# Graph layer and attention: key-weight product placed between the tables and the second gather, one-hot tiles made on GpSimd, unread products in the second gather

**Trace summary.** One profiled execution on the slowest core, in us unless ns is written; L12 is line 12 of the kernel. 1 busy time (PEld: TensorE's weight loads), 2 busy tenths in 40 slices (PEclk: granted clock), 3 DMA queues, 4 the chain that ended last, 5 costly groups with the idle time before them and its releaser, 6 DMA issues.

```text
span 2163.9 us, 34254 instructions
## 1 busy us (share of the span) xinstructions
PE 2032.2 (94%) x12526; PEld 1899.5 (88%) x12526; DVE 1293.5 (60%) x2391; ACT 701.2 (32%) x1011; POOL 954.1 (44%) x893
## 2 busy tenths in 40 slices
PE   6898997776799999999999999999999999999997
PEld 5776675345699999999999999999999999999995
DVE  5884665655455656655556565555565655556565
ACT  2111332432233333333333333333333333333342
POOL 2443444760244544444445444444454444444434
PEclk9999998575899999999999999999999999999999
DMA  4445665861121121111111211121112111211121
GB/s 149 156 169 177 235 241 179 270 190 51 48 82 63 63 85 77 66 62 70 73 62 62 91 71 66 62 78 65 62 62 98 66 64 62 81 62 62 44 87 44
DMA packets 52072, 208.66 MB, mean 96 GB/s; under 512 B 6284, under 2 KB 10412, under 8 KB 36914
## 3 DMA queue, kind: packets, MB, share of 16 engines
q1 hardware_dynamic: 38738, 164.42, 21.0%
q0 software_dynamic: 13280, 43.53, 6.5%
HBM read 184.83 MB, written 23.09 MB: 96 GB/s over the span
## 4 chain that ended last, share of the span: by engine, by line
PE 81%; DVE 6%; DMA 4%; issue 4%; POOL 3%; ACT 2%; SPq 0%; DVEq 0%; POOLq 0%; ACTq 0%
PE ps L1179 23%; PE ps L1181 23%; PE ps L1180 23%; PE ps L1374 5%; DMA msg<-h_table,row_i 3%; PE ps L1427 3%; POOL tile_val L499 2%; PE ps L1244 1%; ACT wr_h L590 1%; DVE msg_l L776 1%; PE ps L1245 1%; DVE wr_l L776 1%; DMA wr_raw<-in_w_rel_t 1%; ACT msg_h L590 0%; DVE ht_l L776 0%
## 5 line engine op out<-in xcount | busy, mean ns | idle before, releaser
L1179 PE MATMUL ps<-z_h,w_h 128*128 128x314 f32 x2048 | 641.2, 313 | 3.8 <-DVE acc L1036 3.8
L1181 PE MATMUL ps<-z_h,w_l 128*128 128x314 f32 x2048 | 630.1, 308 | 0.0
L1180 PE MATMUL ps<-z_l,w_h 128*128 128x314 f32 x2048 | 627.6, 306 | 0.0
L525 POOL TENSOR_TENSOR w_l<-w_raw,w_h 128x512 fp32r<-128x512 f32 x256 | 335.0, 1336 | 224.2 <-ACT w_h L590 219.9
L1179 PEld LDWEIGHTS ps<-z_h,w_h 128*128 128x128 f32 x2048 | 386.5, 189 | 5.8 <-DVE acc L1036 3.9
L1180 PEld LDWEIGHTS ps<-z_l,w_h 128*128 128x128 f32 x2048 | 387.4, 189 | 0.2
L1181 PEld LDWEIGHTS ps<-z_h,w_l 128*128 128x128 f32 x2048 | 385.8, 188 | 0.0
L552 POOL TENSOR_TENSOR prob<-prob,srec 125x400 f32<-125x400 f32 x160 | 136.6, 853 | 486.8 <-DVE srec L1059 486.8
L1036 DVE TENSOR_TENSOR acc<-acc,ps 128x314 f32<-128x314 f32 x512 | 239.3, 478 | 124.6 <-PE ps L1181 124.5
L685 ACT ACTIVATE prob<-prob 125x400 f32<-125x400 f32 x160 | 86.0, 538 | 528.3 <-DVE prob L1055 528.3
L569 POOL TENSOR_TENSOR zacc<-zacc,zsq 128x628 f32<-128x628 f32 x128 | 197.4, 1542 | 134.7 <-ACT zsq L710 134.7
(11 more groups left out here) (225 smaller groups left out, 3435.9 us busy)
## 6 DMA issues: line engine op xcount, KB each, us to landing
w_raw<-in_wz_w SPq DMA_DIRECT2D x64, 1024.0 KB, 4.8
wq_raw<-in_wq_t SPq DMA_DIRECT2D x32, 1024.0 KB, 6.7
h_table<-hout SPq DMA_DIRECT2D x80, 250.0 KB
wr_raw<-in_w_rel_t SPq DMA_DIRECT2D x17, 1024.0 KB, 9.0
brow<-bqk_rows SPq DMA_DIRECT2D x32, 195.3 KB
wkv<-in_w_kv SPq DMA_DIRECT2D x4, 1024.0 KB
brel<-in_b_rel SPq DMA_DIRECT2D x16, 250.0 KB
msg<-h_table,row_i POOLq DMA_INDIRECT x166, 5.4
```

The source lines that it names most:

```text
L525: pool.tensor_tensor(w1_l[f][:, h, :], w1_raw[:, h, :], w1_h[f][:, h, :].bitcast(F32), ALU.subtract).then_inc(S["w1_lo"], 1)
L1179: pe.matmul(dst, lh, rh, start=start, stop=False)
L1180: pe.matmul(dst, lh, rl, start=False, stop=False)
L1181: return pe.matmul(dst, ll, rh, start=False, stop=stop)
```

**Timings so far.**

| what | before |
|---|---|
| time, median of 3 runs | 2164.38 us (2163.29 to 2165.07) |
| profiled execution, its own time | 2165.67 us |
| its span | 2163.9 us |
| mean granted clock of TensorE | 0.957 of full speed |
| PE busy | 2032.2 us (94%) |
| DVE busy | 1293.5 us (60%) |
| ACT busy | 701.2 us (32%) |
| POOL busy | 954.1 us (44%) |

**Computes.**

```python
def gnn(input, heads, tails, rel, W_self, b_self, W_rel, b_rel):      # N = 625, E = 10000, D = 512, R = 8
    h_self = input @ W_self.T + b_self
    H_all = einsum('rod,nd->rno', W_rel, input) + b_rel[:, None, :]   # 16 tables
    msg_to_heads = H_all[rel, tails]
    msg_to_tails = H_all[rel + R, heads]
    agg = segment_sum(msg_to_heads, heads, N) + segment_sum(msg_to_tails, tails, N)
    return relu(h_self + agg)

def ffn(x, ...):                                                      # G = 8, H = 16, L = 100, D = 512
    xn = l2norm(x) * gamma_norm
    q = (xn @ Wq_w + Wq_b).reshape(b, s, G, H, 128)
    kv = xn @ Wkv_w + Wkv_b
    k, v = kv[..., :G * 128], kv[..., G * 128:]
    w = silu(k @ aw1_w + aw1_b) @ aw2_w + aw2_b
    w = (softmax(w, -1) / s + softmax(w, -2) / L) / 2
    kc, vc = einsum('bsd,bsl->bld', k, w), einsum('bsd,bsl->bld', v, w)
    att = softmax(q kc / sqrt(128))                                   # by group and head
    z = (att vc).reshape(b, s, G * H * 128)
    h1 = silu((l2norm(z) * wz_g1) @ wz_w1 + wz_b1)
    return silu((l2norm(h1) * wz_g2) @ wz_w2 + wz_b2)

x = x + gnn(layernorm(x), src, dst, edge_type_8, ...)
return x + ffn(layernorm(x)[None], ...)[0]
```

**Modification.** The one-hot tiles: `tile_hot` is gone from DVE, and POOL makes each `tile_val` by ten instructions that compare and multiply. The self table's blocks 2, 3 and 4 come first and do not wait for `unpacked`; blocks 0 and 1 follow. `keys_weights` runs once between the tables and the second gather instead of within it; its weights `wkt` load at table 4, into the space of `wq_raw0` and `w1_raw`, whose loads, with that of `wkv`, move behind most of the gather. Block numbers of tiles are read eight at a time. Each tile of the second gather gets two products in front whose result nobody reads.

```diff
--- before.py
+++ after.py
@@ -97,8 +97,11 @@
     ones = whole.put("ones", [128, 128])
     ones_r = whole.put("ones_r", [1, RB], F32R)
     colc = whole.put("colc", [128, C_END])
+    raw_at = whole.at
     wq_raw0 = whole.put("wq_raw0", [128, HU, D])
     w1_raw = whole.put("w1_raw", [128, HU, FH])
+    wkt = Shelf(raw_at).put("wkt", [128, G, D])
+    assert whole.at - raw_at == 4 * G * D
     kf = whole.put("kf", [128, G, L])
     vc_h = whole.put("vc_h", [L, G, DK], F32R)
     vc_l = whole.put("vc_l", [L, G, DK], F32R)
@@ -137,7 +140,6 @@
     wr_l = graph.put("wr_l", [128, 2, KB, D], F32R)
     late = Shelf(wr_at)
     wkv = late.put("wkv", [128, KB, 2 * G * DK])
-    wkt = late.put("wkt", [128, G, D])
     assert late.at <= graph.at
 
     msg_at = graph.at
@@ -173,7 +175,6 @@
     base_m = early.put("base_m", [EP, 2, NB])
     tb = [early.put(f"tb{i}", [1, MC]) for i in range(2)]
     lane_hot = early.put("lane_hot", [EP, SK, SB, MP], F32R)
-    tile_hot = early.put("tile_hot", [EP, SK, SB, MC])
     tile_val = early.put("tile_val", [EP, SK, SB, 2, MC], F32R)
     sorted_i = early.put("sorted_i", [MP, MC], I32)
     rel_i = early.put("rel_i", [MP, MC], I32)
@@ -249,7 +250,7 @@
     S = {n: sem(n) for n in (
         "edges_in", "cols_in", "consts", "pad_zero", "dve", "ln_var", "ln_sd", "rows_ready", "rows_t", "xn_hi",
         "xn_lo", "xg_ready", "wr_hi", "wr_lo", "table_mm", "hout_ready", "edge_cols", "blocks_ready",
-        "val_step", "vals_ready", "cs_mm", "cs_ready", "rank_mm", "hots_ready", "vals_hot", "sort_mm", "unpacked",
+        "val_step", "vals_ready", "cs_mm", "cs_ready", "rank_mm", "pos_ready", "hots_ready", "vals_hot", "sort_mm", "unpacked",
         "bself_in", "bself_hi", "bself_lo", "hot_ready", "msg_hi", "msg_lo", "seg_mm", "agg_mm", "x1_ready", "x1_saved",
         "lm_in", "kv_in", "a1_mm", "a1_hi", "a1_lo", "c1_ready", "hid_mm", "hid_ready", "wt_mm", "wt_ready",
         "wt2_max", "wt2_exp", "wt2_ready", "wt_t", "w_sh", "w_exp", "w_ready", "lm_mm", "lm_ev", "ct_ready",
@@ -282,7 +283,7 @@
 
     SORT_AT = [2 * NB + 1 + q * (6 * NB - 1) // SQ for q in range(SQ)]
     TILES_AT = [8 * NB + 1 + t // 2 if t < 2 * (8 * NB - 1) else 2 * R * NB - 1 for t in range(MD)]
-    KEYS_AT = MD + MD // 2
+    RL = 8
 
     def over_units(eng, step):
 
@@ -356,10 +357,8 @@
                     .then_inc(h_saved[j % 2][b], 16)
             if j + 2 < R2:
                 load_brel(j + 2, j % 2)
-            if j == 3:
-                sp.dma_start(wq_raw0[:, :, :].rearrange("p h d -> p (h d)"), wq_t[0]).then_inc(wq_in[0], 16)
-            if j == 5:
-                sp.dma_start(w1_raw[:, :, :].rearrange("p h d -> p (h d)"), wz_w1[0, 0]).then_inc(S["w1_in"], 16)
+            if j == 4:
+                sp.dma_start(wkt[:, :, :], wk_t).then_inc(S["lm_in"], 16)
             if j == 6:
                 sp.dma_start(a1w[:, :, :], aw1).then_inc(S["lm_in"], 16)
                 sp.dma_start(a2w[:, :], aw2).then_inc(S["lm_in"], 16)
@@ -367,12 +366,12 @@
                 sp.dma_start(rowc[:, 1:2], aw2_b).then_inc(S["lm_in"], 16)
 
         sp.wait_ge(S["table_mm"], NB * (R2 + 1))
-        for g in range(G):
-            sp.wait_ge(S["seg_mm"], MD + 2 * (g + 1))
-            sp.dma_start(wkt[:, g, :], wk_t[:, g, :]).then_inc(S["lm_in"], 16)
+        sp.wait_ge(S["a1_mm"], 1)
+        sp.wait_ge(S["seg_mm"], 2 * MD - MR)
         for kb in range(KB):
-            sp.wait_ge(S["seg_mm"], MD + 2 * G + 8 * (kb + 1))
             sp.dma_start(wkv[:, kb, :], w_kv[:, kb, :]).then_inc(S["kv_in"], 16)
+        sp.dma_start(wq_raw0[:, :, :].rearrange("p h d -> p (h d)"), wq_t[0]).then_inc(wq_in[0], 16)
+        sp.dma_start(w1_raw[:, :, :].rearrange("p h d -> p (h d)"), wz_w1[0, 0]).then_inc(S["w1_in"], 16)
 
         sp.wait_ge(S["agg_mm"], NB)
         sp.dma_start(bvb[:, :], b_v.to_broadcast([L, G * DK])).then_inc(S["kv_in"], 16)
@@ -493,13 +492,16 @@
         pool.wait_ge(S["vals_ready"], 3)
         for q in range(SQ):
             k = q % SK
-            pool.wait_ge(S["hots_ready"], 2 * (q + 1))
+            if q == 0:
+                pool.wait_ge(S["pos_ready"], 1)
             if q >= SK:
                 pool.wait_ge(S["sort_mm"], q + 1 - SK)
-            pool.tensor_tensor(tile_val[:, k, :, :, :],
-                               tile_hot[:, k, :, :].unsqueeze(2).to_broadcast([EP, SB, 2, MC]),
-                               vals[:, q * SB:(q + 1) * SB, :].unsqueeze(3).to_broadcast([EP, SB, 2, MC]),
-                               ALU.mult).then_inc(S["vals_hot"], 1)
+            for c in range(SB):
+                for a in range(2):
+                    e = q * SB + c
+                    ins = pool.tensor_scalar(tile_val[:, k, c, a, :], tile_no[:, :], tile_of[:, e:e + 1],
+                                             vals[:, e, a:a + 1], ALU.is_equal, ALU.mult)
+            ins.then_inc(S["vals_hot"], 1)
 
 
         pool.wait_ge(S["unpacked"], 2)
@@ -633,10 +635,9 @@
             for t in range(MD):
                 if i > SELF and TILES_AT[t] // NB == table_no(i):
                     split_msg(t)
+        hi_a1()
         for t in range(MD, 2 * MD):
             split_msg(t)
-            if t == KEYS_AT + MR:
-                hi_a1()
 
 
         act.wait_ge(S["ln_var"], 2)
@@ -823,9 +824,6 @@
 
                 dve.wait_ge(S["sort_mm"], q + 1 - SK)
             part = slice(q * SB, (q + 1) * SB)
-            dve.tensor_tensor(tile_hot[:, k, :, :], spread(tile_of[:, part], [EP, SB, MC]),
-                              tile_no[:, :].unsqueeze(1).to_broadcast([EP, SB, MC]), ALU.is_equal)\
-                .then_inc(S["hots_ready"], 1)
             dve.tensor_tensor(lane_hot[:, k, :, :], spread(lane_of[:, part], [EP, SB, MP]),
                               lane_no[:, :].unsqueeze(1).to_broadcast([EP, SB, MP]), ALU.is_equal)\
                 .then_inc(S["hots_ready"], 1)
@@ -889,6 +887,7 @@
         link(dve.tensor_copy(tile_of[:, :], pos_tile[:, :]))
         link(dve.scalar_tensor_tensor(out=lane_of[:, :], in0=tile_of[:, :], scalar=-float(MP), in1=pos[:, :],
                                       op0=ALU.mult, op1=ALU.add))
+        dve.nop().then_inc(S["pos_ready"], 1)
         split_wr(2)
         for n in range(NB + 1, 2 * NB):
             drain(n)
@@ -915,10 +914,9 @@
             lo(a1_l[:, :, :], ps[:, 7, 0:KB * L].rearrange("p (k l) -> p k l", k=KB), a1_h[:, :, :], "a1_lo")
             dve.tensor_tensor(c1[:, :], ps[0:L, 6, 0:1], rowc[:, 0:1], ALU.add).then_inc(S["c1_ready"], 1)
 
+        lo_a1()
         for t in range(MD, 2 * MD):
             split_msg(t)
-            if t == KEYS_AT + MR:
-                lo_a1()
 
 
         for b in range(NB):
@@ -1216,6 +1214,7 @@
         def sort(q):
 
             d, s, k = q // SN, q % SN, q % SK
+            pe.wait_ge(S["hots_ready"], q + 1)
             pe.wait_ge(S["vals_hot"], q + 1)
             for c in range(SB):
                 mm = pe.matmul(ps[:, d, 0:2 * MC], lane_hot[:, k, c, :],
@@ -1236,23 +1235,33 @@
                 tile_block[0:1, d, n:n + count], engines=[mybir.EngineType.PE], min_val=0, max_val=NB - 1,
                 skip_runtime_bounds_check_because="the block is a sum of NB - 1 comparisons")[1]
 
+        def keep_busy():
+
+            for _ in range(2):
+                pe.matmul(ps[0:RB, 5, :], xn_h[:, 0, 0:RB], xn_h[:, 0, 0:D], start=True, stop=True)
+
         def segment(t, block_of):
             k = t % MR
+            if t >= MD:
+                keep_busy()
             pe.wait_ge(S["hot_ready"], t + 1)
             pe.wait_ge(S["msg_lo"], t + 1)
             dst = ps[0:RB, bass.ds(block_of, 1), :].rearrange("p b d -> p (b d)")
             pe.matmul(dst, hot[:, k, 0:RB], msg_h[:, k, :], start=False, stop=False)
             pe.matmul(dst, hot[:, k, 0:RB], msg_l[:, k, :], start=False, stop=False).then_inc(S["seg_mm"], 1)
 
+        block_regs = {}
+
         def segments(ts):
-            if ts:
-                blocks = tile_blocks(ts[0] // MD, ts[0] % MD, len(ts))
-                for t, block_of in zip(ts, blocks):
-                    segment(t, block_of)
+            for t in ts:
+                d, n = t // MD, t % MD
+                if n % RL == 0:
+                    block_regs[d] = tile_blocks(d, n, min(RL, MD - n))
+                segment(t, block_regs[d][n % RL])
 
         def keys_weights():
 
-            pe.wait_ge(S["lm_in"], 16 * (4 + G))
+            pe.wait_ge(S["lm_in"], 16 * 5)
             pe.wait_ge(S["cols_in"], 16)
             pe.wait_ge(S["hout_ready"], NB * R2)
             for kb in range(KB):
@@ -1269,8 +1278,9 @@
             pe.wait_ge(S["wr_lo"], i + 1)
             if i == SELF:
 
-                pe.wait_ge(S["unpacked"], 2)
-                for b in range(NB):
+                for b in (2, 3, 4, 0, 1):
+                    if b == 0:
+                        pe.wait_ge(S["unpacked"], 2)
                     block_mm(i, b, ps[0:RB, b, :], False).then_inc(S["table_mm"], 1)
```

(6 more changed lines are left out.)

**Estimate beforehand.** It took PE to bound the table building (busy 103.6 of 113.0 us) and the matmul engine the unchanged unit loop. 4 us lost, 8 and 4 won gave 8 us less, 2156 us, range 2143 to 2188.

**After the run.** Slower: a run takes 4.4% more time than it did.

The changed kernel takes 2259.76 us (median of 4 runs, 2254.35 to 2263.77) against 2163.84 us (2162.51 to 2165.07): 1.0442 of the time before, 95% interval 1.0415 to 1.0469. It is 96 us slower.

The account below looks back on a forecast made before the run.

Parts of the forecast that it names:

- the price of the small POOL instructions: Sorts, tables 2 to 7: ten small POOL instructions per `tile_val` take about 2.4 to 2.6 us, from a 258 ns row.
- The forecast's own way to the other side: Sorts: small POOL instructions cost 0.35 us, a step 4.7, sorts end some 38 us later, 2190 us; slower 0.34.
- 3.7 against 3.5 us a step: Sorts: a step takes 3.7 us against 3.5 now; over 32 steps some 4 us lost, instead of 9 us won.
- Instead of one instruction of 840 columns, ten of 84: Sorts: each `tile_val` made with ten small POOL instructions instead of one, about 2.4 to 2.6 us against 1.62 us.
- POOL loses 1.2 us a step to DVE: Sorts: POOL still loses `lane_hot`, about 0.8 us, and a share of the weight splits, about 0.4 us.
- DVE's relief: Sorts: the change deletes `tile_hot` on DVE, 37.5 us.
- 8 us won behind the last sort: Behind the last sort: three blocks cover PE's wait for the unpacking, 6.4 us and about 2 us of clock.
- 4 us won in the second gather: Second gather: key-weight product done ahead, under the first tiles' latency; part given back, 4 us won.
- The stall of 6.65 us: Second gather: POOL stands still 6.65 us until ring buffers come free, while the key-weight product holds PE 10.8 us.
- That the last tiles would meet the late weight loads: End of the second gather: late weight loads meet the last tiles, giving back part of the win; no separate size.
- The unread products cost nothing on the path: Second gather: a tile comes every 1.4 to 1.5 us; four products take 0.9, or 1.7 at low clock, absorbed by the ring.
- their warmth is gone behind the gather: Behind the second gather: little of the unread products' warmth outlives the normalisation; no size given.

**Why the prediction was wrong.**

Forecast were 2156 us, 8 us less, within 2143 to 2188; it became 2260 us. One term of the sum failed, the price of the small POOL instructions, and it is the main cause: with the one-hot tiles of the kernel before put back and all else of the change kept, the kernel takes 2146.5 us against 2163.8; with the new one-hot tiles alone it takes 2272.3 us.

*Ten small POOL instructions in 2.4 to 2.6 us for a `tile_val`, and with what POOL loses to DVE 3.7 us for each of the 32 steps of the sorts.* Wrong. One instruction takes 0.65 us undisturbed and 0.75 us on the mean, and a step took 7.2 us ((282.4 - 51.5) / 32, from the start of the first `tile_val` instruction to the start of the last), so that the 32 steps end 112 us later. The forecast's 258 ns for one came from a row of nearly the same width and as many operations, but with two constants, and multiply and add. Measured beside each other on 84 columns: two constants with multiply and add 264 ns, two operands from SBUF 416, and those with a compare 651. The price that I took was right for the form it came from; the two features in which the new instruction differs, 152 and 235 ns, make it 2.5 times as dear. Whether the 235 ns belong to the compare as such, or multiply and add is a cheap pair, isn't shown: on 160 columns a lone multiply by a constant took 623 ns in the kernel before, and a lone compare 597. Both rows were there as a warning, though priced by the column, 3.7 to 3.9 ns against 3.2, they look almost as cheap as the row I took. The forecast's own way to the other side, 0.35 us a piece, was still half the price, and its 2190 us lay outside the stated range. The sum had a slip too, which did not decide: 3.7 against 3.5 us a step is 6 us over 32 steps, not 4.

*Instead of one instruction of 840 columns, ten of 84.* The forecast did not ask what part of the price does not go with the columns. In the new form widths of 42, 84 and 128 took 517, 651 and 796 ns: 3.2 ns a column and 382 ns fixed. Ten pieces pay 3.8 us for being ten, more than twice the 1.6 us of the one instruction that they replace.

*POOL loses 1.2 us a step to DVE.* About right: mean less median, 753 - 652 = 101 ns an instruction, 1.0 us a step. It wasn't what mattered, and neither did DVE's relief: the 37.5 us of `tile_hot` lay on an engine that no longer set the pace.

*8 us won behind the last sort, where three blocks of the self table cover PE's wait.* About right. With the one-hot tiles as before the stretch from the last sort to the second gather is 6.8 us shorter; in the whole change 5.4. There PE comes out of its waits for POOL at 1.2 GHz (granted clock 0.60 from 285 to 288 us), and its first products stand 0.43 us apart instead of 0.23.

*4 us won in the second gather.* Right in direction, too small: 10.0 us with the one-hot tiles as before, 9.0 in the whole change. The stall of 6.65 us, in which POOL waited for ring buffers while PE did the key-weight product, went, as forecast. That the last tiles would meet the late weight loads was forecast too, but not its size: 14.5 us from the last issue to the residual sum instead of 8.0 (16.2 in the whole change). Moved behind the last tile, the loads left 7.0. What the sum lacked is that the issues themselves got shorter, from a mean of 1.11 us to 0.98 us with the one-hot tiles as before, 83 * 0.125 = 10.4 us. The stall's end (6.3 us, 7.6 us between two issues less the usual 1.3) and the later landing of the last tiles (6.5 us) cancel, so that the 10 us won are those of the shorter issues; the forecast had no such term, so its right direction here is partly luck.

Where that came from can be read in what DVE does when an issue begins. For each tile DVE makes `msg_l`, an instruction of 0.69 us that reads two SBUF tiles, and `hot`, one of 0.28 us that reads one. Timeline of POOL and DVE in the kernel before and in the changed one:

```profile
474.01 0.69 DVE L776 TENSOR_TENSOR msg_l<-msg,msg_h 128x512 fp32r<-128x512 f32 x1 [0.68 <-ACT msg_h L590]
474.26 1.26 POOL L517 DMA_INDIRECT msg<-h_table,row_i  x1 [0.30 <-ACT msg_h L590]
474.62 0.28 DVE L855 TENSOR_SCALAR hot<-node,place 128x125 fp32r<-128x125 f32 x1
...
475.62 0.69 DVE L776 TENSOR_TENSOR msg_l<-msg,msg_h 128x512 fp32r<-128x512 f32 x1 [0.72 <-ACT msg_h L590]
475.82 1.31 POOL L517 DMA_INDIRECT msg<-h_table,row_i  x1 [0.30 <-ACT msg_h L590]
```

```profile
531.69 0.69 DVE L777 TENSOR_TENSOR msg_l<-msg,msg_h 128x512 fp32r<-128x512 f32 x1 [0.51 <-ACT msg_h L592]
532.30 0.28 DVE L853 TENSOR_SCALAR hot<-node,place 128x125 fp32r<-128x125 f32 x1
532.30 0.95 POOL L519 DMA_INDIRECT msg<-h_table,row_i  x1 [0.30 <-issue]
...
533.00 0.69 DVE L777 TENSOR_TENSOR msg_l<-msg,msg_h 128x512 fp32r<-128x512 f32 x1 [0.42 <-ACT msg_h L592]
533.55 0.96 POOL L519 DMA_INDIRECT msg<-h_table,row_i  x1 [0.31 <-issue]
```

An issue that begins while a `msg_l` runs ends 0.82 us after the end of that `msg_l`: 474.70 + 0.82 = 475.52, and 474.26 + 1.26 is the same. In the changed kernel `msg_l` ends 0.08 and 0.14 us after the issue begins, or begins after it, and the issue takes its 0.95 us. Counted over the eight traces and both gathers: 273 issues begin at least 0.05 us after a `msg_l` that then runs on for at least 0.15 us, and every one ends 0.81 to 0.83 us after its end, so that it takes up to 1.45 us. `hot` is not what holds them. It starts where `msg_l` ends, and so often lies within a long issue; but in the 15 issues in which a `hot` starts 0.05 to 0.5 us in without such a `msg_l`, none takes over 0.97 us. Nor does a `msg_l` hold an issue that began ahead of it: in the five kernels of the table below 302 issues have one start within their first 0.9 us, and none takes over 1.03 us. Of the 1055 issues that are not under a `msg_l`, 19 take over 1.1 us, 8 of them as the first of the first gather; what holds these stays open. One of the 15, in the first gather of the kernel before:

```profile
284.50 0.94 POOL L517 DMA_INDIRECT msg<-h_table,row_i  x1 [5.42 <-DVE msg_l L776]
284.76 0.28 DVE L855 TENSOR_SCALAR hot<-node,place 128x125 fp32r<-128x125 f32 x1
284.95 0.69 DVE L776 TENSOR_TENSOR msg_l<-msg,msg_h 128x512 fp32r<-128x512 f32 x1
```

The 83 issues of the second gather, "under `msg_l`" being those just described:

| kernel | issues under `msg_l` | issues over 1.1 us, under / not | mean pace |
|---|---|---|---|
| before | 46 | 39 / 0 | 1.49 us |
| the whole change | 12 | 5 / 0 | 1.28 us |
| one-hot tiles as before | 10 | 5 / 1 | 1.29 us |
| the same, no unread products | 13 | 5 / 0 | 1.28 us |
| the same, loads behind the last tile | 36 | 33 / 0 | 1.39 us |

So the length of an issue goes with the phase between two engines, and not with TensorE's clock (third and fourth line). What sets the phase stays open, but it isn't the edits alone: in the last line it changes within the gather. The first 50 tiles come 1.29 us apart, with 5 issues under `msg_l`, the rest 1.54 us apart, with 31 of 33. That shift lies some 25 tiles ahead of the point at which the earlier loads of the third line begin, and up to there the two kernels do the same. The shift may differ from one execution to the next; the four runs of that kernel spread from 2136.1 to 2145.5 us and the trace is of the slowest, but no trace of a faster one was kept, so this isn't shown. Nor is it shown, then, that the change owes its shorter issues to the placement of the key-weight product.

The Trainium skill, GPSIMD Engine Reference, section 8, says that this engine's SBUF interfaces are shared with VectorE, with contention where VectorE runs in a two-port mode or reads two SBUF inputs. The trace agrees for `msg_l`, which reads two SBUF tiles: 273 of 273 issues wait for its end.

*The unread products cost nothing on the path, and their warmth is gone behind the gather.* Right: 2146.5 us with them, 2146.2 without, while the granted clock in the gather was 1.00 against 0.54 to 0.61. In the 10 us from the first residual sum on, the changed kernel's granted clock was 0.50.

**What to carry to other kernels.**

Price a GpSimd instruction by a row of its own form: the operations, constants or values from SBUF, and the width; here they made 264 or 651 ns of the same 84 columns. Splitting one wide instruction there into ten paid 0.38 us for each piece in the form used here, so count pieces before columns, and don't move work onto that engine because it stands idle: 51.8 of 113 us busy became 225 of 226. A change of several edits should be timed edit by edit: this one held 17 us of gain under 108 us of loss. And before crediting an edit with a faster gather, look at what VectorE runs as each indirect DMA is issued: the same gather ran at 1.29 and at 1.54 us a tile within one trace.

**What the runs showed of the hardware.**

The parts add up in GpSimd's tensor_scalar, with 125 partitions and 84 columns: 264 ns for two constants with multiply and add, 152 ns more for two operands from SBUF, 235 ns more for compare and multiply in place of multiply and add; with all of them 517, 651 and 796 ns on 42, 84 and 128 columns. A lone compare and a lone multiply with a constant took 597 and 623 ns on 160 columns, so what is special may be the pair of multiply and add. Float output or rounded output is the same (643 and 651 ns).

The Trainium skill, GPSIMD Engine Reference, section 4.1, calls one-input elementwise work there roughly line-rate and two-input work the slower kind. For the form measured here at several widths the runs disagree, and the measurement decides: one input tile with compare and multiply took 3.2 ns a column, where the two-input multiply of 840 columns took 1.9 (1.59 us, all of it counted).

An indirect DMA issue of 0.95 us that begins while VectorE runs a subtraction of two SBUF tiles (`msg_l`, 0.69 us) ends 0.82 us after that subtraction, in 273 of 273 such issues, and takes up to 1.45 us. One that begins ahead of it is not held: none of 302 took over 1.03 us. With 46 of 83 issues so held the mean issue was 1.11 us, with 10 it was 0.98: 10 us in a gather.

An instruction of 264 ns on GpSimd that began beside a VectorE instruction with two SBUF inputs took 0.58 us once, and 1.10 us another time.

Two unread products per tile held the granted clock at 1.00 through a gather in which TensorE otherwise ran at 0.54 to 0.61; where nothing waits for TensorE, that is worth nothing.
